# Gated scan with layer norm and FP8 product: b written over h~ in PSUM, four banks for h~, four slots for z and a

**Profile.** One profiled execution on the slowest core, in us unless ns is written; L12 is line 12 of the kernel. 1 busy time (PEld: TensorE's weight loads), 2 busy tenths in 40 slices (PEclk: granted clock), 3 DMA queues, 4 the chain that ended last, 5 costly groups with the idle time before them and its releaser, 6 DMA issues.

```text
span 417.4 us, 6531 instructions
## 1 busy us (share of the span) xinstructions
PE 397.3 (95%) x1884; PEld 185.8 (45%) x1884; DVE 353.0 (85%) x510; ACT 333.4 (80%) x544; POOL 329.7 (79%) x405
## 2 busy tenths in 40 slices
PE   3999998999899999999999999999999999999991
PEld 2754443444344444444444444444444444444450
DVE  4887979999999999999878777877877779997985
ACT  3975799799788888878888888888788889997560
POOL 5587799999999999999988787878887786845642
PEclk9999999999999999999999999999999999999996
DMA  7947088667999999999999899999989999999844
GB/s 229 302 151 169 10 152 202 125 127 197 208 231 187 237 166 201 229 198 217 196 227 194 200 180 170 222 178 230 183 209 162 214 192 205 198 188 187 155 102 101
DMA packets 174260, 77.54 MB, mean 186 GB/s; under 512 B 98956, under 2 KB 165004, under 8 KB 174220
## 3 DMA queue, kind: packets, MB, share of 16 engines
q1 hardware_dynamic: 173136, 76.56, 89.8%
q10 hardware_dynamic: 1084, 0.53, 0.5%
HBM read 36.18 MB, written 16.78 MB: 127 GB/s over the span
## 4 chain that ended last, share of the span: by engine, by line
PE 73%; POOL 14%; DVE 5%; issue 3%; DMA 2%; ACT 1%; SPq 1%; POOLq 0%; DVEq 0%
PE py L974 11%; PE pz L962 10%; PE ph L962 10%; PE pz L957 10%; PE ph L957 10%; PE ph L956 10%; PE pz L956 10%; POOL xn L454 3%; POOL rstd L442 2%; POOL var_eps L437 2%; POOL a L482 2%; POOL minus_mean L439 1%; POOL kq L468 1%; POOL out_sb L475 1%; SPq L336 1%
## 5 line engine op out<-in xcount | busy, mean ns | idle before, releaser
L956 PE MATMUL ph<-x_hi,w_hi 128*128 128x512 f16 (+1 forms) x256 | 95.9, 376 | 1.9 <-DVE b L783 1.8
L956 PE MATMUL pz<-x_hi,w_hi 128*128 128x512 f16 x252 | 95.5, 379 | 1.3 <-DMA x_hi<-n_hi 0.9
L957 PE MATMUL ph<-x_hi,w_lo 128*128 128x512 f16 (+1 forms) x256 | 95.8, 376 | 0.0
L957 PE MATMUL pz<-x_hi,w_lo 128*128 128x512 f16 x252 | 95.5, 379 | 0.0
L475 POOL TENSOR_TENSOR out_sb<-out_sb,x_again 128x512 f32<-128x512 f32 x56 | 81.8, 1464 | 9.7 <-DMA x_again<-in_L_attn_x_dram 5.8
L604 ACT ACTIVATE z<-pz,cols,unscale 128x512 f32<-128x512 f32 x64 | 49.5, 773 | 40.1 <-PE pz L962 40.1
L454 POOL TENSOR_SCALAR xn<-x_ring,minus_mean,rstd 128x512 f32<-128x512 f32 x64 | 63.7, 996 | 7.0
L741 DVE TENSOR_TENSOR n_lo<-xn,n_hi 128x512 f16<-128x512 f32 x60 | 44.4, 740 | 29.0 <-ACT n_hi L546 28.3
L482 POOL TENSOR_SCALAR a<-one_minus_z 128x512 f32<-128x512 f32 x64 | 42.4, 662 | 33.2 <-ACT one_minus_z L609 30.5
L962 PE MATMUL pz<-x_lo,w_hi 128*128 128x512 f16 (+1 forms) x260 | 65.9, 376 | 0.6 <-DMA x_lo<-n_lo 0.6
L962 PE MATMUL ph<-x_lo,w_hi 128*128 128x512 f16 (+1 forms) x264 | 66.0, 373 | 0.0
(11 more groups left out here) (93 smaller groups left out, 541.6 us busy)
## 6 DMA issues: line engine op xcount, KB each, us to landing
x_ring<-in_L_attn_x_dram SPq DMA_DIRECT2D x14, 1024.0 KB, 6.3
x_again<-in_L_attn_x_dram SPq DMA_DIRECT2D x56, 256.0 KB, 4.8
out_dram<-out_sb SPq DMA_DIRECT2D x56, 256.0 KB, 4.8
x_ring<-in_L_attn_x_dram SPq DMA_DIRECT2D x16, 256.0 KB, 5.9
out_dram<-x_ring SPq DMA_DIRECT2D x4, 256.0 KB, 4.1
out_dram<-out_sb SPq DMA_DIRECT2D x6, 128.0 KB, 2.6
w_natural<-in_L_attn_Wz_dram SPq DMA_DIRECT2D x8, 64.0 KB, 3.8
w_natural<-in_L_attn_Wz_dram SPq DMA_DIRECT2D x4, 128.0 KB, 3.8
```

Source lines behind the costliest of these rows:

```text
L956: pe.matmul(dst, w_hi[:, w, kb, cut], x_hi[:, slot, tiles, kb], start=(kb == 0), stop=False)
L957: pe.matmul(dst, w_lo[:, w, kb, cut], x_hi[:, slot, tiles, kb], start=False, stop=False)
```

**Old kernel.**

- time, median of 3 (lowest, highest): 420.22 us (420.05, 420.33)
- the profiled execution: time, span: 419.17 us, 417.4 us
- busy: TensorE, VectorE, ScalarE, GpSimd: 397.3, 353.0, 333.4, 329.7 us
- share of the chain that ended last: TensorE, GpSimd, VectorE: 73%, 14%, 5%
- mean granted clock of TensorE: 0.992 of full speed

**Task.**

```python
xn = _layernorm(x, axis=-1)
# gated recurrence
z = sigmoid(einsum('btd,ed->bte', xn, Wz) + bz)
h_tilde = einsum('btd,ed->bte', xn, Wh) + bh
log_a = log(1.0 - z + 1e-08)
b = z * h_tilde
h = scan over t of  h_t = exp(log_a_t) * h_(t-1) + b_t
# FP8 product
y = dot((xn.astype(bfloat16) / s_in).astype(fp8), (kernel / s_k).astype(fp8)) * (s_in * s_k)
out = x + h + (y.astype(bfloat16) + bias)
```

**Change tried.** VectorE writes b over the h~ it is made of, in PSUM, and the scan reads b from there; b's slots in SBUF go. `ph` has four banks, the two of `pw` among them; z and a have four slots each, and 1 - z is written to a's slot, where GpSimd adds its small constant in place. TensorE writes an h~ bank again once the scan of four steps before is done, ScalarE writes z once the b of four steps before is there, and 1 - z once that step's scan is done. GpSimd's own wait for a scan goes. While the weights are turned at the start, blocks 0, 2 and 3 use `py`'s banks and block 1 the last two of `ph`.

```diff
--- before.py
+++ after.py
@@ -49,7 +49,7 @@

     LAG = 8
     EXTRA_BACK = range(54, 62)
-    H_SLOTS, BF_SLOTS, X_SLOTS, SCALE_SLOTS = 10, 12, 3, 12
+    H_SLOTS, BF_SLOTS, X_SLOTS, SCALE_SLOTS, GATE_SLOTS = 10, 12, 3, 12, 4

     def backs(s):
         done = max(0, s - LAG) + sum(e < s for e in EXTRA_BACK)
@@ -146,10 +146,8 @@
         x_lo = sb("x_lo", [P, 2, TT, KB, P], F16)
         x_q = sb("x_q", [P, 2, TT, KB, P], BF16)

-        z = sb("z", [P, 2, GT], F32)
-        one_minus_z = sb("one_minus_z", [P, 2, GT], F32)
-        a = sb("a", [P, 2, GT], F32)
-        b = sb("b", [P, 2, GT], F32)
+        z = sb("z", [P, GATE_SLOTS, GT], F32)
+        a = sb("a", [P, GATE_SLOTS, GT], F32)
         h_first = sb("h_first", [P, 2, GT], F32)
         y_bf = sb("y_bf", [P, 2, GT], BF16)
         y_biased = sb("y_biased", [P, 2, GT], BF16)
@@ -157,9 +155,9 @@
         out_sb = sb("out_sb", [P, 2, BLOCKS, P], F32)

         pz = ps("pz", [P, 2, TT, P], F32)
-        ph = ps("ph", [P, 2, TT, P], F32)
+
+        ph = ps("ph", [P, GATE_SLOTS, TT, P], F32)
         py = ps("py", [P, 2, TT, P], F32)
-        pw = ps("pw", [P, 2, KB, P], F32)

         tile_loaded = [sem(f"tile{i}_loaded") for i in range(2 * TT)]
         x_loaded = [sem(f"x_loaded{i}") for i in range(X_SLOTS)]
@@ -277,6 +275,13 @@
         def columns(eb, of, blocks=slice(0, BLOCKS)):

             return of[:, blocks, eb * BLOCK:(eb + 1) * BLOCK]
+
+        def w_bank(w, eb):
+
+            return ph[:, 2 + w] if eb == 1 else py[:, w]
+
+        def b_of(s, tiles=slice(0, TT)):
+            return flat(ph[:, s % GATE_SLOTS, tiles])

         def first_bank(t):

@@ -477,9 +482,7 @@

             def gate(s):
                 pool.wait_ge(one_minus_z_ready, s + 1)
-                if s >= 2:
-                    pool.wait_ge(h_ready, s - 1)
-                nc.gpsimd.tensor_scalar(a[:, s % 2], one_minus_z[:, s % 2], 1.0, A_EPS,
+                nc.gpsimd.tensor_scalar(a[:, s % GATE_SLOTS], a[:, s % GATE_SLOTS], 1.0, A_EPS,
                                         ALU.mult, ALU.add).then_inc(a_ready, 1)

             def tile(t):
@@ -534,7 +537,7 @@

             def split_w(w, eb):
                 act.wait_ge(w_turned, 2 * eb + w + 1)
-                nc.scalar.activation(w_hi[:, w, :, eb * P:(eb + 1) * P], (pw, py)[eb % 2][:, w], ACT.Copy).then_inc(w_hi_ready, 1)
+                nc.scalar.activation(w_hi[:, w, :, eb * P:(eb + 1) * P], w_bank(w, eb), ACT.Copy).then_inc(w_hi_ready, 1)

             def high_part(t):
                 g, i = t // TT, t % TT
@@ -599,14 +602,14 @@
                 act.wait_ge(pz_done, s + 1)
                 if s == 0:
                     act.wait_ge(cols_ready, 1)
-                if s >= 2:
-                    act.wait_ge(b_ready, s - 1)
-                nc.scalar.activation(z[:, s % 2], flat(pz[:, s % 2]), ACT.Sigmoid, scale=unscale[:, 0, s % EB:s % EB + 1],
+                if s >= GATE_SLOTS:
+                    act.wait_ge(b_ready, s - GATE_SLOTS + 1)
+                nc.scalar.activation(z[:, s % GATE_SLOTS], flat(pz[:, s % 2]), ACT.Sigmoid, scale=unscale[:, 0, s % EB:s % EB + 1],
                                      bias=cols[:, s % EB:s % EB + 1]).then_inc(z_ready, 1)
                 act.wait_ge(z_ready, s + 1)
-                if s >= 2:
-                    act.wait_ge(a_ready, s - 1)
-                nc.scalar.activation(one_minus_z[:, s % 2], z[:, s % 2], ACT.Identity, scale=-1.0,
+                if s >= GATE_SLOTS:
+                    act.wait_ge(h_ready, s - GATE_SLOTS + 1)
+                nc.scalar.activation(a[:, s % GATE_SLOTS], z[:, s % GATE_SLOTS], ACT.Identity, scale=-1.0,
                                      bias=1.0).then_inc(one_minus_z_ready, 1)

             sum_rows(0, 0)
@@ -713,7 +716,7 @@
             def split_w_lo(w, eb):
                 cut = slice(eb * P, (eb + 1) * P)
                 dve.wait_ge(w_hi_ready, 2 * eb + w + 1)
-                v.tensor_tensor(w_lo[:, w, :, cut], (pw, py)[eb % 2][:, w], w_hi[:, w, :, cut], ALU.subtract).then_inc(w_lo_ready, 1)
+                v.tensor_tensor(w_lo[:, w, :, cut], w_bank(w, eb), w_hi[:, w, :, cut], ALU.subtract).then_inc(w_lo_ready, 1)

             def scale_bh(eb):
                 dve.wait_ge(row_inv_ready, eb)
@@ -780,7 +783,7 @@
                 dve.wait_ge(z_ready, s + 1)
                 if s < EB:
                     dve.wait_ge(bh_ready, s + 1)
-                v.scalar_tensor_tensor(b[:, s % 2], flat(ph[:, s % 2]), bh_scaled[:, s % EB:s % EB + 1], z[:, s % 2],
+                v.scalar_tensor_tensor(b_of(s), b_of(s), bh_scaled[:, s % EB:s % EB + 1], z[:, s % GATE_SLOTS],
                                        ALU.add, ALU.mult).then_inc(b_ready, 1)

             def scan_from(s):
@@ -794,7 +797,7 @@
                 start = scan_from(s)
                 dve.wait_ge(a_ready, s + 1)
                 dve.wait_ge(b_ready, s + 1)
-                v.tensor_tensor_scan(h_of(s), a[:, s % 2], b[:, s % 2], start, ALU.mult, ALU.add).then_inc(h_ready, 1)
+                v.tensor_tensor_scan(h_of(s), a[:, s % GATE_SLOTS], b_of(s), start, ALU.mult, ALU.add).then_inc(h_ready, 1)

             def add_y(k):
                 dve.wait_ge(h_ready, k + 1)
@@ -819,11 +822,11 @@
                 for half, tiles in enumerate(HALVES):
                     tokens = slice(tiles.start * P, tiles.stop * P)
                     dve.wait_ge(ph_half_done, half + 1)
-                    v.scalar_tensor_tensor(b[:, s % 2, tokens], flat(ph[:, (s + half) % 2, tiles]),
-                                           bh_scaled[:, eb:eb + 1], z[:, s % 2, tokens],
+                    v.scalar_tensor_tensor(b_of(s + half, tiles), b_of(s + half, tiles),
+                                           bh_scaled[:, eb:eb + 1], z[:, s % GATE_SLOTS, tokens],
                                            ALU.add, ALU.mult).then_inc(b_half_ready, 1)
                     dve.wait_ge(b_half_ready, half + 1)
-                    v.tensor_tensor_scan(h_of(s)[:, tokens], a[:, s % 2, tokens], b[:, s % 2, tokens], start,
+                    v.tensor_tensor_scan(h_of(s)[:, tokens], a[:, s % GATE_SLOTS, tokens], b_of(s + half, tiles), start,
                                          ALU.mult, ALU.add).then_inc(h_half_ready, 1)
                     start = h_of(s)[:, tokens.stop - 1:tokens.stop]
                     dve.wait_ge(h_half_ready, half + 1)
@@ -858,7 +861,7 @@
             split_w_lo(1, 0)
             scale_rows(1)
             dve.wait_ge(cols_turned, 1)
-            v.tensor_copy(cols[:], py[:, 0, 0, 0:3 * EB]).then_inc(cols_ready, 1)
+            v.tensor_copy(cols[:], ph[:, 3, 0, 0:3 * EB]).then_inc(cols_ready, 1)
             first_low_part(2)
             measure(4)
             split_w_lo(0, 1)
@@ -934,12 +937,13 @@
                     pe.wait_ge(w_scaled_by_act, w + 1)
                 else:
                     pe.wait_ge(w_scaled_by_pool, 2 * (eb - 2) + w + 1)
-                if eb == 1:
+                if eb == 1 and w == 1:
                     pe.wait_ge(cols_ready, 1)
                 if eb >= 2:
-                    pe.wait_ge(w_lo_ready, 2 * (eb - 2) + w + 1)
+
+                    pe.wait_ge(w_lo_ready, (0, 0, 0, 4)[eb] + w + 1)
                 for kb in range(KB):
-                    last = pe.transpose((pw, py)[eb % 2][:, w, kb], wnat[:, eb, w, kb * P:(kb + 1) * P], ident[:])
+                    last = pe.transpose(w_bank(w, eb)[:, kb], wnat[:, eb, w, kb * P:(kb + 1) * P], ident[:])
                 last.then_inc(w_turned, 1)

             def turn_x(t):
@@ -991,14 +995,14 @@
             def last_step(s):
                 g, eb = s // EB, s % EB
                 for half, tiles in enumerate(HALVES):
-                    pe.wait_ge(b_ready, s - 1 + half)
-                    project_hi(ph[:, (s + half) % 2, tiles], 1, eb, g % 2, tiles)
-                    project_lo(ph[:, (s + half) % 2, tiles], 1, eb, g % 2, tiles).then_inc(ph_half_done, 1)
+                    pe.wait_ge(h_ready, s + half - GATE_SLOTS + 1)
+                    project_hi(ph[:, (s + half) % GATE_SLOTS, tiles], 1, eb, g % 2, tiles)
+                    project_lo(ph[:, (s + half) % GATE_SLOTS, tiles], 1, eb, g % 2, tiles).then_inc(ph_half_done, 1)

             pe.wait_ge(consts_ready, 4)
             def keep_busy(n):
                 for _ in range(n):
-                    pe.transpose(py[:, 1, 0], ident[:], ident[:])
+                    pe.transpose(ph[:, 2, 0], ident[:], ident[:])

             turn_x(0)
             keep_busy(3)
@@ -1006,7 +1010,7 @@
             turn_x(1)
             turn_w(1, 0)
             pe.wait_ge(rows_loaded, 3 * 16)
-            small = py[:, 0, 0]
+            small = ph[:, 3, 0]
             pe.transpose(small[:, 0:2 * EB], gate_rows[:], ident[0:2 * EB, 0:2 * EB])
             pe.wait_ge(bias_row_ready, 1)
             pe.transpose(small[:, 2 * EB:3 * EB], bias_row[:], ident[0:EB, 0:EB]).then_inc(cols_turned, 1)
@@ -1044,10 +1048,10 @@
```

(8 more changed lines are left out.)

**Effect.** The edit saved 1.0% of the run time.

The kernel after takes 415.61 us (415.01 to 416.63, 4 runs) against 420.13 us (419.51 to 420.33, 4 runs) of the kernel before beside it: ratio 0.9897, 95% interval 0.9875 to 0.9919. It is faster by 4.5 us by the medians, 1.0%, and the interval stays clear of 1. The forecast of 418.4 us had the direction, but less than half of the size, and its range (416.4 to 420.4) missed the time.

A forecast was written before the change was run, and what follows sets the result against it. The prediction took GpSimd's tiles and the transposes ahead of TensorE's gapless run as the bound; 1.3 us there plus 0.3 in the tail and a little more made about 1.8 us, giving 418.4 us, range 416.4 to 420.4.

The forecast's parts named there:

- TensorE's gapless stretch keeps its length: From about 115 to 404 us TensorE has no gap; no matmul goes, so only earlier idle time and the tail move.
- GpSimd's tiles and the transposes behind them set the end: The chain ending last runs through GpSimd's tiles to transposes landing at 112.9 us, which start TensorE's gapless run.
- Two engines in each other's way over SBUF: VectorE's scan and GpSimd's addition to out_sb slow each other; b in PSUM leaves the scan one SBUF stream less.
- GpSimd gets back about 0.15 us of a step: In eight to ten steps before 103 us, bringing the transposes 1.2 to 1.5 us earlier.
- TensorE's two waits: Ahead of the gapless run: 1.8 us for b, 1.0 us for transposed tiles; with the tail, gain capped near 4 us.
- Four banks of h~ remove the wait for b: TensorE's 1.8 us wait, from a bank freed only every second step, goes; alone that gives nothing.
- a little more: Extra gain where GpSimd's gate no longer waits for a scan, taking the sum from 1.3 + 0.3 to about 1.8 us.
- The tail gives 0.3 us: In the last step, the difference of VectorE's half scans, 1.25 us beside a GpSimd addition and 0.94 without, may come back.
- The scan might read PSUM more slowly, 422 us: Strongest opposite case: 0.2 us more a step over ten steps, tiles 2 us later; chance of slower 0.10.

The follow-up runs named there:

- smaller fill: The kernel after, with GpSimd also filling 128 x 1024 unread bytes ahead of the tile in each of the last 61 steps: 417.19 us, ratio 0.9946.
- larger fill: The kernel after, with GpSimd also filling 128 x 1216 unread bytes ahead of the tile in each of the last 61 steps: 418.43 us, ratio 0.9975.

**Why the forecast had the direction right and the size wrong.**

The main cause: before the change the scan read both its operands, a and b, in SBUF, and while it ran GpSimd got no instruction done (and the scan waited in turn for GpSimd's addition): in the trace before, 56 of GpSimd's instructions began within a scan, and none was done more than 0.03 us ahead of the scan's end. With b in PSUM they run side by side: 113 began within a scan, and 59 of them were done ahead of its end. GpSimd's busy time fell from 329.7 to 265.4 us, 1.0 us a step over 64 steps, with the same instructions; the transposed tiles that TensorE waited for landed 3.05 us earlier, and the tail became 0.69 us shorter. With b alone moved to PSUM and the old two slots and waits everywhere, the kernel took 415.67 us, 0.9922 of the time before; with the new banks and slots and b back in SBUF it took 419.80 us, 1.0016 of the time before.

- **TensorE's gapless stretch keeps its length: right.** It is busy for all of the 100 us from 200 to 300 us in both kernels, and all the gain lies ahead of 115 us or in the tail.
- **GpSimd's tiles and the transposes behind them set the end, so only what frees GpSimd counts: right.** A fill of 1.11 us a step that GpSimd did beside the changed kernel, with the scans left at 1.28 us, put the landing back from 109.7 to 112.5 us and the time from 415.50 to 418.43 us, beside 419.85 us before. Of the 1.4 us that this leaves, 0.7 us are the tail, where VectorE's own half scans stayed short; the rest is not settled.
- **Two engines in each other's way over SBUF, and b in PSUM takes one of the scan's streams away: right.** An instruction of 0.19 us on a single column took 0.98 us when it began within a scan and ended when the scan did. The Trainium skill says this of the two engines in "SBUF — State Buffer", section "SBUF: two separate sides": the port pair that they share goes as a whole to one of them, a VectorE instruction with two SBUF inputs (or one in a 2-port performance mode) or a GpSimd instruction that reads SBUF, and the other is blocked for the whole instruction. By that rule an instruction of VectorE with only one SBUF input, outside those modes, shuts nobody out, and the trace agrees: var_eps took 0.19 us in each of 26 starts within the making of b, and rstd 0.55 us in the mean of 49 within a scan of b from PSUM.
- **GpSimd gets back about 0.15 us of a step: this is the step that failed.** The runs showed 1.0 us of GpSimd's time a step. The 0.15 us was sized from the wrong row: GpSimd's addition of x to out_sb, 1.46 us in the mean and 1.26 at best. That instruction got no shorter (1.57 us after), and in the chain of waits from 86 to 100 us before it took 1.26 to 1.28 us, its time when undisturbed. The loss lay in the four instructions by which GpSimd makes a tile. Two of them often began while the scan ran: var_eps, 540 ns in the mean before and 191 after, and rstd, 916 and 562. The other two then often began within VectorE's next instructions with two inputs in SBUF: minus_mean, 377 and 201, and xn, 996 and 795. These four make 2829 and 1749 ns, 1.08 us a tile. The trace of before already told this: 128 x 1 elements took 0.98 us at 99.36 us in the very chain of waits that the forecast rested on, and 0.19 us elsewhere. With 1 us a step and not 0.15, the size is bounded by another thing, the time that TensorE stands still.
- **TensorE's two waits (1.8 us for b, 1.0 us for the transposed tiles) and the tail cap the gain near 4 us: close as a number, wrong in its parts.** Landing and tail gave 3.05 + 0.69 us. But the second wait largely stayed: for the transposed tiles TensorE stood still for 1.2 us before and 0.9 us after. From 30 to 115 us it stood still for 3.7 us before and 1.0 us after. The wait for b gave 1.8 us of that, the transposed tiles 0.3, and short waits between 30 and 40 us, which the forecast didn't count, gave 0.55; the other 0.35 us of the landing is not placed. With the forecast's own 0.3 us for the tail the cap would also have been 3.1 us. So that it came near is in part luck. The chain after no longer runs through GpSimd (0% of the span, 14% before): it runs from z's matmuls through ScalarE to the transposes, and GpSimd stands idle for 89.3 us ahead of its a. By that chain more time for GpSimd would buy nothing, which no run tried; of its 64 us, 3 came through to the end.
- **Four banks of h~ remove the wait for b: beside the point.** With two banks and b in PSUM the wait was gone as well, and with four banks and b in SBUF it turned into waits of 0.7 and 2.0 us for transposed tiles. Either remedy ends the wait for b; only b's place gave time. The runs with and without the new slots (415.50 and 415.67 us, each with b in PSUM, ratios 0.9899 and 0.9922 with intervals that overlap) show no use of them, and none of the scan's wait that GpSimd's a was freed of, which the forecast counted as a little more.
- **The tail gives 0.3 us: wrong, it gave 0.69.** The second half scan of 0.94 us was taken for the undisturbed one. It too ran beside an addition of GpSimd, at 410.04 us for 0.72 us. With b in PSUM the same two additions run beside the halves, and both halves take 0.75 us.
- **The scan might read PSUM more slowly, 422 us: it doesn't.** It takes 1.28 us from either when nothing is in its way, and making b took 742 ns with PSUM as the target, 733 before.

**What to carry to other kernels.**

Look for an instruction whose duration doesn't fit its shape, above all a tiny one on GpSimd: if it ends together with a VectorE instruction that reads two operands in SBUF, its excess is the price of the collision, and it counts where the chain of waits runs through that engine. Here moving one operand of the VectorE instruction to PSUM removed it at no cost to that instruction (1.28 us from either). Size such a gain from all instructions that begin inside the long one, and from those that it pushes into the next collision; then cap it by all the time that the engine which is busy all along stands still, and take a wait for a buffer as a fault of the buffers only after asking whether the engine that frees it was late.

**What the runs showed of the hardware that was not expected.**

- A GpSimd fill, which reads nothing, was not held up: 949 ns in the mean over 61 steps, 951 ns once at the start of the kernel after. The scans beside it read b in PSUM and so tell nothing of this; the sum with y and the making of the low part, which read two operands in SBUF, do. Six of the smaller fills began inside one of these and took 0.95 us, nine of the larger ones 1.11 to 1.12 us, as elsewhere, and 39 sums with y that began inside a larger fill took 0.72 to 0.75 us, as in the kernel before.
- The collisions are not gone, some moved: the sum with y, which still reads h and y in SBUF, went from 753 to 903 ns in the mean of its larger group, and the addition to out_sb from 1464 to 1574 ns. Neither lies in the chain that ended last ahead of 115 us.
- A small GpSimd instruction can be held twice in a row: var_eps by the scan (0.98 us), then minus_mean by the next VectorE instruction with two SBUF inputs (0.63 us instead of 0.19).
- TensorE's granted clock can fall after a wait in the middle of the kernel: with b back in SBUF and four banks it stood still for 2.0 us from 108.7 us, and the clock was 0.50 of full speed from 111 to 114 us. After gaps of 1.65 us (the smaller fill) and 1.74 us (the larger) it stayed at 1.00.
